# A decoder's narrow attention: score matmuls over 72 stack rows, no zero fill of the rest, and the position table behind the splits

## The chip, the cores and the metric

The kernel runs on one core of a Trainium2 chip (trn2). The metric is the device time of one execution in microseconds; a kernel's time is the median of its runs. The profile is one execution recorded instruction by instruction. The engines are TensorE (PE; its weight loads stand apart as PEld), VectorE (DVE), ScalarE (ACT), GpSimd (POOL) and SyncE (SP), which here only issues DMAs.

## The reference

The whole is a decoder of two layers on `x` (4 batches of 512 tokens, width 128) with a context of 77 tokens per batch. Each layer is a self attention, a cross attention and a mixture of experts, each with a residual and a layer norm. The change touches the first two attentions of layer one, with 16 heads of 8 columns:

```python
q = (x @ Wq).reshape(b, s, h, hd).transpose(0, 2, 1, 3)      # k, v alike; hd = 8
dist = jnp.clip(jnp.abs(r[None, :] - r[:, None]), 0, CLIP)   # CLIP = 16
scores = jnp.einsum('bhqd,bhkd->bhqk', q, k) * rel_emb[dist]
scores = jnp.where(causal, -jnp.inf, scores)
attn = jax.nn.softmax(scores / np.sqrt(hd), axis=-1)
ctx = jnp.einsum('bhqk,bhkd->bhqd', attn, v)
x = _layernorm(x + ctx @ Wo + bo)
# cross attention: one key/value head of 8 columns for all 16 query heads
scores = jnp.einsum('bhqd,bkd->bhqk', qp, kp)
```

## The kernel before, in words

The program is a row of blocks with a barrier of all engines between them: an engine enters the next block only when every engine has finished the last. Within a block each engine has its own list of instructions, in the order in which the code writes them, and semaphores tie the lists together. SP's DMAs go out in the order of its list.

**The stacks.** The scores want FP32 precision from BF16 matmuls. So each projected query and key matrix is split into three BF16 parts (`split_parts`: cast, subtract, cast, subtract, cast), and a score is one matmul over 9 x 8 = 72 rows, all pairs of a query part and a key part. The rows of a head lie on the partitions of `QX` and `KX`, which have 128 partitions, two slots (batches, alternating) of 16 heads and 512 tokens. The parts reach them by way of DRAM (`split_parts`, the tensor): an item (batch, query or key) is stored by one DMA of 384 KB (L261), and `load_stacks` brings a batch back by 18 DMAs of 128 KB, 8 rows each (L353).

**The projection block** of the self attention, `narrow_projections`, runs over eight items: batch 0 to 3, in each first the query, then the key. PE projects an item into PSUM (L283) and, with each query, the batch's values (L290). ACT copies the item to `a_FULL`, two buffers (L308). VectorE splits it into `a_PARTS`, four buffers (L185 to L190), and with each query copies the values to `a_VN` (L333). SP stores each item when it is split. Behind item 3 (the key of batch 1) SP waits for the landing of stores 0 and 1 and for the zero fills, and issues the loads of batch 0; then it stores items 4 to 7 and waits until all stores have landed. The loads of batches 1 to 3 are issued in the next block, the causal attention.

**Beside the projections** the block carries work of its caller, in a tuple `Beside`: a load for SP, and a part for each engine. For the self attention, `distance_tables` gives a small load of `rel_emb`, a mask made by POOL, and the position table `a_TAB` made by VectorE: a few set-up operations, then 16 pairs of a compare (L1312) and an add (L1314). Whether VectorE's part stands ahead of the splits or behind them is set by whether the tuple has a part for ACT (`beside.scalar`). Before, it has: `zero_rows` fills rows 64 to 127 of both slots of `KX` on ACT, and on POOL those of `QX`. SP's loads write rows 64 to 71 again.

**The attentions.** `narrow_causal_attention` computes scores over all 128 rows of the stacks (L888); rows 72 to 127 are zero. `narrow_cross` uses the same `QX` with keys in a tile of 96 rows and reads 96 rows (`SROWS`, L1430). Its own projection block (`b_...`) has four items and no zero fill, and its VectorE part stands behind the splits.

Of the kernel before, what the change touches and what calls it, by code (L numbers as in the profile page):

```python
# [8 lines left out]
ACT = mybir.ActivationFunctionType  # L9
AX = mybir.AxisListType  # L10

P = 128
B = 4
S = 512
# [3 lines left out]
KC = 77  # L18
H = 16
HD8 = P // H  # L20
# [3 lines left out]
GROUPS = H // GH  # L24
STEPS = B * GROUPS
CW = P // GH
NPART = 3
SROWS = 96
NE = 8
HID0 = 512  # L30
HID1 = 256
# [167 lines left out]
    c.KX = c.sb("KX", [P, 2 * H, S], BF16, ctx)  # L199


def zero_rows(c, engine, stack, s_rows):

    nc = c.nc
    for slot in range(2):
        rows = stack[64:P, slot * H:(slot + 1) * H, :]
        if stack is c.QX:
            nc.gpsimd.memset(rows, 0.0).then_inc(s_rows, 1)  # L210
            engine.wait_ge(s_rows, slot + 1)
        else:
            some = c.neghalf[64:P, 0:1].rearrange("p (a b) -> p a b", a=1).broadcast_to([P - 64, H, S])
            nc.scalar.activation(rows, some, ACT.Copy, scale=0.0).then_inc(s_rows, 1)


class Beside(NamedTuple):

    load: Callable
# [1 line left out]
    tensor: Callable  # L221
    vector: Callable
    scalar: Callable = None
    s_rows: tuple = None


def narrow_projections(c, tag, own, scratch, QX, KX, s_qx, wq, wk, wv, bq=None, bk=None, bv=None, qscale=1.0,
                       beside=None):

    nc = c.nc
    W = c.sb(f"{tag}_W", [P, 3, P], F32, own)
    BQK = c.sb(f"{tag}_BQK", [P, 2], F32, own)
    BV = c.sb(f"{tag}_BV", [P, P], F32, own)
    FULL = c.sb(f"{tag}_FULL", [P, 2, S], F32, own)
    PARTS = c.sb(f"{tag}_PARTS", [P, STORES, NPART, S], BF16, own)
    kinds = [0] if wk is None else [0, 1]
    items = [(b, w) for b in range(B) for w in kinds]
    s_w, s_bias, s_proj, s_full, s_split, s_v, s_vn = (  # L240
        c.sem(f"{tag}_p{n}") for n in ("w", "bias", "proj", "full", "split", "v", "vn"))
    s_store = [c.sem(f"{tag}_store{i}") for i in range(STORES)]
    weights = [w for w in (wq, wk, wv) if w is not None]
    biases = [w for w in (bq, bk, bv) if w is not None]

    with nc.Block() as block:
        @block.sync
        def _(sp):
            for i, w in enumerate((wq, wk, wv)):
                if w is not None:  # L250
                    sp.dma_start(W[:, i, :], w).then_inc(s_w, 16)
            for i, v in enumerate((bq, bk)):
                if v is not None:
                    sp.dma_start(BQK[:, i:i + 1], col(v)).then_inc(s_w, 16)
            if bv is not None:
                sp.dma_start(BV[:, :], row(bv)).then_inc(s_w, 16)
            if beside:
                beside.load(sp)
            for i, (b, w) in enumerate(items):
                sp.wait_ge(s_split, SPLIT_OPS * (i + 1))  # L260
                sp.dma_start(scratch[b, w], PARTS[:, i % STORES]).then_inc(s_store[i % STORES], 16)  # L261
                if w == kinds[-1] and b == 1:
                    for k in range(len(kinds)):
                        sp.wait_ge(s_store[k], 16)
                    if beside and beside.s_rows:
                        for rows in beside.s_rows:
                            sp.wait_ge(rows, 2)
                    load_stacks(nc, sp, scratch, 0, QX, KX, s_qx)
            for i in range(STORES):
                sp.wait_ge(s_store[i], 16 * (len(items) // STORES))  # L270

        @block.gpsimd
        def _(pool):
            if beside:
                beside.pool(pool)

        @block.tensor
        def _(pe):
            pe.wait_ge(s_w, 16 * (len(weights) + len(biases)))
            for i, (b, w) in enumerate(items):  # L280
                if i >= 2:
                    pe.wait_ge(s_full, i - 1)
                nc.tensor.matmul(c.ps_s[:, i % 2, :], W[:, w, :], c.XT[:, b * S:(b + 1) * S],  # L283
                                 start=True, stop=True).then_inc(s_proj, 1)
                if w == 0 and wv is not None:
                    if b >= 2:
                        pe.wait_ge(s_vn, b - 1)
                    for m in range(QT):
                        n = b * QT + m
                        last = nc.tensor.matmul(c.ps_t[:, b % 2, m * P:(m + 1) * P], c.XT[:, n * P:(n + 1) * P],  # L290
                                                W[:, 2, :], start=True, stop=True)
                    last.then_inc(s_v, 1)
            if beside:
                beside.tensor(pe)

        @block.scalar
        def _(act):
            if beside and beside.scalar:
                beside.scalar(act)
            if bq is not None:  # L300
                act.wait_ge(s_bias, 1)
            for i, (b, w) in enumerate(items):
                act.wait_ge(s_proj, i + 1)
                if i >= 2:
                    act.wait_ge(s_split, SPLIT_OPS * (i - 1))
                scale = qscale if w == 0 else 1.0
                if (bq, bk)[w] is None:
                    ins = nc.scalar.activation(FULL[:, i % 2, :], c.ps_s[:, i % 2, :], ACT.Copy, scale=scale)  # L308
                else:
                    ins = nc.scalar.activation(FULL[:, i % 2, :], c.ps_s[:, i % 2, :], ACT.Identity,  # L310
                                               bias=BQK[:, w:w + 1], scale=scale)
                ins.then_inc(s_full, 1)

        @block.vector
        def _(dve):
            if beside and beside.scalar:
                beside.vector(dve)
            chain = Chain(s_split)
            dve.wait_ge(s_w, 16 * (len(weights) + len(biases)))
            if bq is not None:  # L320
                nc.vector.tensor_scalar(BQK[:, 0:1], BQK[:, 0:1], qscale, None, ALU.mult).then_inc(s_bias, 1)
            for i, (b, w) in enumerate(items):
                dve.wait_ge(s_full, i + 1)
                if i >= STORES:
                    dve.wait_ge(s_store[i % STORES], 16 * (i // STORES))
                part = lambda j: PARTS[:, i % STORES, j, :]
                split_parts(nc, dve, chain, FULL[:, i % 2, :], part)
                if w == 0 and wv is not None:
                    dve.wait_ge(s_v, b + 1)
                    dst = c.VN[:, b * QT:(b + 1) * QT, :]  # L330
                    src = c.ps_t[:, b % 2, :].rearrange("p (m d) -> p m d", m=QT)
                    if bv is None:
                        nc.vector.tensor_copy(dst, src).then_inc(s_vn, 1)  # L333
                    else:
                        nc.vector.tensor_tensor(dst, src, BV[:, :].rearrange("p (a d) -> p a d", a=1).broadcast_to([P, QT, P]),
                                                ALU.add).then_inc(s_vn, 1)
            if beside and not beside.scalar:
                beside.vector(dve)
# [521 lines left out]
def narrow_causal_attention(c, tag, own, QX, KX, scratch, s_qx, causal):  # L860
# [5 lines left out]
    nc = c.nc  # L866
# [10 lines left out]
    keys = lambda qt: (qt + 1) * P  # L877

    def score_pair(pe, t, j, pair, first):
# [5 lines left out]
            pe.wait_ge(maxed, 2 * (n - 1) + pair + 1)  # L885
        head = (t % (2 * GROUPS)) * GH + j
        for qt in (2 * pair, 2 * pair + 1):
            last = nc.tensor.matmul(c.ps_s[:, qt, 0:keys(qt)], QX[:, bass.ds(head, 1), qt * P:(qt + 1) * P],  # L888
                                    KX[:, bass.ds(head, 1), 0:keys(qt)], start=True, stop=True)
        last.then_inc(scores, 1)  # L890

    def turn(pe, t, j, qt, first):
# [383 lines left out]
def distance_tables(c, rel, TAB, MASK, own):  # L1276


    nc = c.nc
# [3 lines left out]
    T = c.sb("rel_T", [P, QT * P - near], F32, own)  # L1283
    E = c.sb("rel_E", [P, CLIP + 1], F32, own)
    s_e, s_iota, s_chain = (c.sem(f"rel_{n}") for n in ("e", "iota", "chain"))
    s_rows = c.sem("rel_query_rows"), c.sem("rel_key_rows")

    def load(sp):
        sp.dma_start(E[:, :], row(rel)).then_inc(s_e, 16)
# [1 line left out]
    def pool_part(pool):  # L1291
# [3 lines left out]
        pool.wait_ge(s_iota, 2)  # L1295
        nc.gpsimd.affine_select(out=MASK[:, :], in_=MASK[:, :], compare_op=ALU.is_ge, fill=MASKED,
                                base=0, pattern=[[-1, P]], channel_multiplier=1).then_inc(s_iota, 1)
        pool.wait_ge(s_iota, 3)
        zero_rows(c, pool, c.QX, s_rows[0])

    def vector_part(dve):
        chain = Chain(s_chain)
# [8 lines left out]
        for r in range(CLIP):  # L1311
# [2 lines left out]
            chain.inc(nc.vector.tensor_tensor(TAB[:, near:], TAB[:, near:], T[:, :], ALU.add))  # L1314
            chain.wait(dve)

    return Beside(load, pool_part, lambda pe: None, vector_part,
                  lambda act: zero_rows(c, act, c.KX, s_rows[1]), s_rows)


def narrow_self_attention(c, tag, wq, wk, wv, scratch, rel):
# [83 lines left out]
def narrow_cross(c, tag, own, QX, KX, VB, scratch, s_qx):  # L1405
# [16 lines left out]
    def score(pe, t, j, first):  # L1422
# [4 lines left out]
            pe.wait_ge(lessened, n - NK + 1)  # L1427
        head = (t % (2 * GROUPS)) * GH + j
        for qt in range(QT):
            last = nc.tensor.matmul(c.ps_s[:, j, qt * KC:(qt + 1) * KC], QX[0:SROWS, bass.ds(head, 1), qt * P:(qt + 1) * P],  # L1430
                                    KX[:, bass.ds(t // GROUPS, 1), :], start=True, stop=True)
        last.then_inc(scores, 1)

    with nc.Block() as block:
# [1233 lines left out]
```

## Time and profile before

| | us |
|---|---|
| median of 3 runs | 2125.24 |
| lowest and highest run | 2123.16, 2125.57 |
| span of the profiled execution, first to last instruction | 2118.3 |
| the profiled execution's own time | not listed apart from its span; the median lies 6.9 above the span |
| PE busy | 1782.2 (84%) |
| VectorE busy | 1268.8 (60%) |
| ACT busy | 1016.8 (48%) |
| POOL busy | 143.0 (7%) |

The shares are means over all stages of the program; the stage of the change is a small part of it, and what it waits for is read from its own stretch of the timeline.

### The profile page before, as it was taken

The numbers are of one execution on the slowest core, as the hardware profiler recorded it, in microseconds if no ns is written. First come the engines' busy times: TensorE is split into PE (matmuls) and PEld (weight loads), VectorE is DVE, ScalarE is ACT, GpSimd is POOL, SyncE is SP. The second block draws the span as 40 slices with busy tenths as digits, with TensorE's granted clock in tenths as the row PEclk, the third lists the DMA queues.
The fourth block names the chain that finished last, engine by engine and source line by source line (L and its number), as shares of the span: only waits on it lengthen the run. The fifth ranks groups of instructions, "written<-read, shape, count | busy, mean of one in ns | idle before, by whom it ended". The sixth has DMA issues, their size and how long they took to land. (4 is left out here: it accounts for less than half of the span.)

```text
span 2118.3 us, 31066 instructions
## 1 busy us (share of the span) xinstructions
PE 1782.2 (84%) x9935; PEld 982.5 (46%) x9958; DVE 1268.8 (60%) x3981; ACT 1016.8 (48%) x2074; POOL 143.0 (7%) x228
## 2 busy tenths in 40 slices
PE   4177777486599899979999499999999989979997
PEld 2044444254232222247777144544545455656664
DVE  7398886564555566523333686677666745765445
ACT  3188884264025555534333277667566733332221
POOL 2000001100300000000000200000000002330000
PEclk7599998598579999989999699999999998999999
DMA  1533400430000000010000200000000000000000
GB/s 56 83 43 40 45 0 3 70 51 10 0 1 1 2 1 1 1 31 21 17 14 11 80 1 1 1 1 1 1 1 1 1 1 3 1 8 16 23 15 28
DMA packets 46253, 36.27 MB, mean 17 GB/s; under 512 B 11733, under 2 KB 42682, under 8 KB 46138
## 3 DMA queue, kind: packets, MB, share of 16 engines
q1 hardware_dynamic: 46137, 34.80, 9.1%
q8 instruction: 65, 1.06, 0.2%
q14 instruction: 51, 0.41, 0.1%
HBM read 28.86 MB, written 5.77 MB: 16 GB/s over the span
## 5 line engine op out<-in xcount | busy, mean ns | idle before, releaser
L765 DVE TENSOR_REDUCE c_NM<-ps_s 128x1 f32<-128x512 f32 x256 | 168.0, 686 | 124.5 <-PE ps_s L587 124.4
L1780 ACT ACTIVATE d_PT<-ps_t 128x512 f32<-128x512 f32 x256 | 150.6, 589 | 105.4 <-PE ps_t L1696 105.4
L1771 ACT ACTIVATE d_PR<-d_PR,d_NM 128x512 f32<-128x512 f32 x256 | 184.1, 719 | 32.8 <-DVE d_NM L1842 32.8
L2582 DVE SCALAR_TENSOR_TENSOR X<-ps_t,GATE,X 128x128 f32<-128x128 f32 x272 | 76.7, 345 | 185.0 <-PE ps_t L2507 184.9
L587 PE MATMUL ps_s<-c_KG,c_QG 32*128 32x512 f32 x512 | 184.4, 677 | 0.8 <-DVE c_NM L765 0.8
L993 ACT ACTIVATE a_PR<-a_PR,a_NM 128x128 f32<-128x128 f32 (+3 forms) x256 | 130.0, 556 | 78.2 <-DVE a_NM L974 78.2
L1842 DVE CUSTOM_DVE_ANT_0 d_PR<-ps_s,d_BH 128x512 f32<-128x512 f32 x256 | 165.4, 684 | 0.3 <-PE ps_s L1687 0.2
L903 PE MATMUL ps_t<-ident,a_PR 128*128 128x128 f32 x640 | 116.1, 291 | 50.1 <-ACT a_PT L917 37.5
L604 PE MATMUL ps_t<-c_QG,c_KG 32*128 32x512 f32 x340 | 151.3, 637 | 1.3 <-ACT c_PT L707 1.3
L2544 ACT ACTIVATE f_HT<-ps_s,f_BE 128x512 f32<-128x512 f32 x128 | 87.9, 687 | 129.0 <-PE ps_s L2497 128.3
L707 ACT ACTIVATE c_PT<-ps_t 128x512 f32<-128x512 f32 x170 | 98.8, 598 | 101.4 <-PE ps_t L604 61.6
L1687 PE MATMUL ps_s<-d_K,d_Q 64*128 64x512 f32 x512 | 145.2, 644 | 1.3 <-DVE d_NM L1842 1.3
L1696 PEld LDWEIGHTS ps_t<-ident,d_PR 128*128 128x128 f32 x1024 | 116.8, 141 | 61.2 <-issue 32.5
L1696 PE MATMUL ps_t<-ident,d_PR 128*128 128x128 f32 x1024 | 135.3, 275 | 4.4 <-DVE d_PR L1852 4.3
L1709 PE MATMUL ps_v<-d_PT,d_VB 128*64 128x512 f32 x512 | 137.4, 617 | 0.9 <-DVE d_CT L1860 0.9
L2497 PE MATMUL ps_s<-XT,g_W 128*128 128x512 f32 x288 | 132.1, 602 | 1.5 <-DVE g_HT L2561 1.5
L2507 PEld LDWEIGHTS ps_t<-f_W,f_HT 128*128 128x128 f32 x1024 | 119.2, 192 | 14.8 <-issue 14.4
L2507 PE MATMUL ps_t<-f_W,f_HT 128*128 128x128 f32 x1024 | 119.3, 275 | 0.0
L2497 PE MATMUL ps_s<-XT,f_W 128*128 128x512 f32 x256 | 118.0, 605 | 0.4 <-DMA f_W<-in_L_ffn_w 0.4
L1852 DVE TENSOR_SCALAR d_PR<-d_PR,d_RDEN 128x512 f32<-128x512 f32 x256 | 113.0, 484 | 4.6
L903 PEld LDWEIGHTS ps_t<-ident,a_PR 128*128 128x128 f32 x640 | 70.8, 142 | 96.1 <-ACT a_PT L917 47.9
L2542 ACT ACTIVATE g_GT<-ps_s 128x512 f32<-128x512 f32 x72 | 43.0, 598 | 141.8 <-PE ps_s L2497 141.8
(339 smaller groups left out, 3140.7 us busy)
## 6 DMA issues: line engine op xcount, KB each, us to landing
QX<-split_parts SPq DMA_DIRECT2D x72, 128.0 KB
KX<-split_parts SPq DMA_DIRECT2D x36, 128.0 KB
f_W<-in_L_ffn_w SPq DMA_DIRECT2D x16, 256.0 KB, 3.1
split_parts<-a_PARTS SPq DMA_DIRECT2D x8, 384.0 KB, 10.4
g_W<-in_L_ffn_w SPq DMA_DIRECT2D x24, 128.0 KB, 2.3
split_parts<-b_PARTS SPq DMA_DIRECT2D x4, 384.0 KB, 10.3
X<-in_x SPq DMA_DIRECT2D x4, 256.0 KB
c_QG<-c_NMT SPq DMA_DIRECT2D x64, 2.0 KB
```

The lines of the kernel that those rows point to most:

```text
L587: nc.tensor.matmul(MBANKS[m % 3], QG[head(j, CW), u % 3, qt * P:(qt + 1) * P], KG[head(j, CW), u % 3, :], start=True, stop=True).then_inc( ...
L604: nc.tensor.matmul(KBANKS[m % 3], KG[head(j, CW), t % 3, kt * P:(kt + 1) * P], QG[head(j, CW), t % 3, :], start=True, stop=True).then_inc( ...
L765: nc.vector.tensor_reduce(NM[:, u % 2, j, qt:qt + 1], MBANKS[m % 3], AX.X, ALU.max, negate=True).then_inc(s_max, 1)
L903: last = nc.tensor.transpose(c.ps_t[:, qt % 2, kt * P:(kt + 1) * P], PR[:, j % 2, qt, kt * P:(kt + 1) * P], c.ident[:, :])
L1687: mm = nc.tensor.matmul(c.ps_s[:, 2 * (n % 2) + e, :], Q[half(e), g % 2, qt * P:(qt + 1) * P], K[half(e), g % 2, :], start=True, stop=True)
L1696: mm = nc.tensor.transpose(c.ps_t[:, e, kt * P:(kt + 1) * P], PR[:, n % RING, e, kt * P:(kt + 1) * P], c.ident[:, :])
L1709: mm = nc.tensor.matmul(c.ps_v[half(e), :], VB[:, g % 2, kt, half(e)], PT[:, g % 2, e, kt, :], start=(kt == 0), stop=(kt == QT - 1))
L1771: nc.scalar.activation(PR[:, n % RING, e, :], PR[:, n % RING, e, :], ACT.Exp, scale=-1.0, bias=NM[:, n % RING, e:e + 1], accum_out=DEN[:, ...
L1780: nc.scalar.activation(PT[:, g % 2, e, :, qt * P:(qt + 1) * P], c.ps_t[:, e, :].rearrange("p (k q) -> p k q", q=P), ACT.Copy).then_inc(tak ...
L1842: nc.vector.tensor_tensor_reduce(out=PR[:, n % RING, e, :], in0=c.ps_s[:, 2 * (n % 2) + e, :], in1=BH[:, 2 * p + e, S - P - qt * P:2 * S - ...
L2497: nc.tensor.matmul(c.ps_s[:, ch, :], W[:, (ch % CH) * P:(ch % CH + 1) * P], c.XT[:, b * S:(b + 1) * S], start=True, stop=True).then_inc(s_ ...
L2507: mm = nc.tensor.matmul(c.ps_t[:, b % 2, q * P:(q + 1) * P], HT[:, b % 2, ch, q * P:(q + 1) * P], W2[i][:, ch, :], start=(ch == 0), stop=( ...
```

## The change

Four edits. `zero_rows` and the two semaphores of the fills are taken out, with SP's waits on them. The causal scores read rows 0 to 71 of both stacks in place of 128, and the cross scores 72 rows in place of 96. `distance_tables` has no part for ACT any more; by the rule above, VectorE's part, the table, thereby moves from ahead of the splits to behind them.

```diff
+STACKED = NPART * NPART * HD8
...
-def zero_rows(c, engine, stack, s_rows):
-    nc = c.nc
-    for slot in range(2):
-        rows = stack[64:P, slot * H:(slot + 1) * H, :]
-        if stack is c.QX:
-            nc.gpsimd.memset(rows, 0.0).then_inc(s_rows, 1)
-            engine.wait_ge(s_rows, slot + 1)
-        else:
-            some = c.neghalf[64:P, 0:1].rearrange("p (a b) -> p a b", a=1).broadcast_to([P - 64, H, S])
-            nc.scalar.activation(rows, some, ACT.Copy, scale=0.0).then_inc(s_rows, 1)
...
                     for k in range(len(kinds)):
                         sp.wait_ge(s_store[k], 16)
-                    if beside and beside.s_rows:
-                        for rows in beside.s_rows:
-                            sp.wait_ge(rows, 2)
                     load_stacks(nc, sp, scratch, 0, QX, KX, s_qx)
...
-            last = nc.tensor.matmul(c.ps_s[:, qt, 0:keys(qt)], QX[:, bass.ds(head, 1), qt * P:(qt + 1) * P],
-                                    KX[:, bass.ds(head, 1), 0:keys(qt)], start=True, stop=True)
+            last = nc.tensor.matmul(c.ps_s[:, qt, 0:keys(qt)], QX[0:STACKED, bass.ds(head, 1), qt * P:(qt + 1) * P],
+                                    KX[0:STACKED, bass.ds(head, 1), 0:keys(qt)], start=True, stop=True)
...
-        pool.wait_ge(s_iota, 3)
-        zero_rows(c, pool, c.QX, s_rows[0])
...
-    return Beside(load, pool_part, lambda pe: None, vector_part,
-                  lambda act: zero_rows(c, act, c.KX, s_rows[1]), s_rows)
+    return Beside(load, pool_part, lambda pe: None, vector_part)
...
-            last = nc.tensor.matmul(c.ps_s[:, j, qt * KC:(qt + 1) * KC], QX[0:SROWS, bass.ds(head, 1), qt * P:(qt + 1) * P],
-                                    KX[:, bass.ds(t // GROUPS, 1), :], start=True, stop=True)
+            last = nc.tensor.matmul(c.ps_s[:, j, qt * KC:(qt + 1) * KC], QX[0:STACKED, bass.ds(head, 1), qt * P:(qt + 1) * P],
+                                    KX[0:STACKED, bass.ds(t // GROUPS, 1), :], start=True, stop=True)
```

In the lists of instructions a row is a line of the code, an operation, what it writes and reads, the semaphores that it waits for and how often it stands in a row. Lines of the changed kernel lie about 20 lower.

VectorE, start of the projection block, before: the table's first operations, and the step from its last pair to the first split (`a_pfull` is ACT's copy, `rel_chain` the table's own chain).

```order
L314 UNCONDITIONAL_BRANCH [waits barrier_Pool_Activation_PE_DVE_SP_release]
L1305 TENSOR_SCALAR rel_E<-rel_E 128x17 [waits rel_iota,rel_e]
L1306 CAST rel_D<-rel_DI 128x144
L1308 COPY a_TAB<-rel_E 128x368 [waits rel_chain]
...
L1314 TENSOR_TENSOR a_TAB<-a_TAB,rel_T 128x144 [waits rel_chain]
L185 CAST a_PARTS<-a_FULL 128x512 [waits a_pfull,a_pw,rel_chain]
L188 TENSOR_TENSOR a_FULL<-a_FULL,a_PARTS 128x512 [waits a_psplit]
```

The same place of the changed kernel, and the step from the last split to the table, which is now the end of VectorE's list in this block.

```order
L296 UNCONDITIONAL_BRANCH [waits barrier_Pool_Activation_PE_DVE_SP_release]
L186 CAST a_PARTS<-a_FULL 128x512 [waits a_pfull,a_pw]
L189 TENSOR_TENSOR a_FULL<-a_FULL,a_PARTS 128x512 [waits a_psplit]
...
L191 CAST a_PARTS<-a_FULL 128x512 [waits a_psplit]
L1284 TENSOR_SCALAR rel_E<-rel_E 128x17 [waits rel_iota,rel_e,a_psplit]
L1285 CAST rel_D<-rel_DI 128x144
L1287 COPY a_TAB<-rel_E 128x368 [waits rel_chain]
...
L231 UNCONDITIONAL_BRANCH [waits rel_chain]
```

The 36 operations of the table have moved from ahead of the first split to behind the last one; the first split no longer stands behind `rel_chain`.

ACT, the projection block, before: the fill of `KX` stands ahead of the eight copies.

```order
L296 UNCONDITIONAL_BRANCH [waits barrier_Pool_Activation_PE_DVE_SP_release]
L214 ACT_TABLE_LOAD
L214 ACTIVATE KX<-neghalf 64x8192 x2
L308 ACTIVATE a_FULL<-ps_s 128x512 [waits a_pproj] x2
L308 ACTIVATE a_FULL<-ps_s 128x512 [waits a_psplit,a_pproj] x6
```

ACT, the same block of the changed kernel.

```order
L278 UNCONDITIONAL_BRANCH [waits barrier_Pool_Activation_PE_DVE_SP_release]
L290 ACT_TABLE_LOAD
L290 ACTIVATE a_FULL<-ps_s 128x512 [waits a_pproj] x2
L290 ACTIVATE a_FULL<-ps_s 128x512 [waits a_psplit,a_pproj] x6
L231 UNCONDITIONAL_BRANCH
```

The two fills are gone and the table load of ACT's function keeps its place at the head, ahead of the first wait. On POOL the two fills of `QX` are gone as well; SP's list differs in one row only, the first load, which waited for `rel_query_rows`, `rel_key_rows` and two stores and now waits for the two stores.

## Rows read from the trace of the kernel before

**Rows 1.** The head of the profile's page.
```profile
span 2118.3 us, 31066 instructions
```

**Rows 2.** Timeline, 12 to 120 us: start, length (us), engine, line, operation.
```profile
13.44 13.90 POOL L210 MEMSET QX<- 64x8192 bf16 x2
13.72 13.94 ACT L214 ACTIVATE KX<-neghalf 64x8192 bf16<-64x8192 f32 x2
15.35 1.97 PE L283 MATMUL ps_s<-XT,a_W 128*128 128x512 f32 x2 [3.79 <-DMA a_W<-in_L_attn_Wv]
...
16.39 4.00 DVE L1305 TENSOR_SCALAR rel_E<-rel_E 128x17 f32<-128x17 f32 x1 [4.23 <-DMA rel_E<-in_L_attn_rel_emb]
...
17.11 1.91 PE L290 MATMUL ps_t<-a_W,XT 128*128 128x128 f32 x8
...
20.50 7.05 DVE L1308 COPY a_TAB<-rel_E 128x368 f32<-128x368 f32 x1
...
27.68 1.09 ACT L308 ACTIVATE a_FULL<-ps_s 128x512 f32<-128x512 f32 x2
27.78 0.29 DVE L1312 TENSOR_SCALAR rel_T<-rel_D,rel_E 128x144 f32<-128x144 f32 x1
...
38.20 0.31 DVE L1314 TENSOR_TENSOR a_TAB<-a_TAB,rel_T 128x144 f32<-128x144 f32 x1
38.55 0.43 DVE L185 CAST a_PARTS<-a_FULL 128x512 bf16<-128x512 f32 x1
...
51.59 0.29 SPq L353 DMA_DIRECT2D QX<-split_parts  x1
...
63.17 0.43 DVE L190 CAST a_PARTS<-a_FULL 128x512 bf16<-128x512 f32 x1
...
76.10 4.89 SPq L261 DMA_DIRECT2D split_parts<-a_PARTS  x4
98.55 0.29 SPq L353 DMA_DIRECT2D QX<-split_parts  x1
...
119.18 1.99 SPq L353 DMA_DIRECT2D KX<-split_parts  x1
```

**Rows 3.** Waits of SP's queue, 10 to 100 us: total, times, longest.
```profile
SPq L270 <- DMA split_parts<-a_PARTS: 17.0, 2, 16.2
```

**Rows 4.** Stretches: length; busy us of PE, PEld, DVE, ACT, POOL; PE clock, DMA, GB/s.
```profile
63.60:98.50 34.90, 0.00 (x0) 0.00 (x0) 0.00 (x1) 0.00 (x0) 0.00 (x0) 0.50 0.60 94
98.50:349.00 250.50, 195.97 (x1449) 108.81 (x1472) 218.07 (x1248) 207.13 (x464) 12.68 (x64) 0.98 0.26 29
410.00:505.00 95.00, 79.74 (x680) 53.13 (x680) 63.34 (x155) 64.29 (x139) 6.32 (x16) 0.90 0.30 38
640.00:1000.00 360.00, 325.86 (x1885) 131.45 (x1878) 184.07 (x372) 171.12 (x317) 13.13 (x16) 0.97 0.03 7
```

**Rows 5.** Timeline of the second attention's projection block, 378 to 382 us.
```profile
378.24 6.62 PE L283 MATMUL ps_s<-XT,b_W 128*128 128x512 f32 x8 [3.66 <-DMA b_BQK<-in_L_xattn_bq]
380.42 0.69 ACT L310 ACTIVATE b_FULL<-ps_s,b_BQK 128x512 f32<-128x512 f32 x1 [5.20 <-PE ps_s L283]
381.14 0.43 DVE L185 CAST b_PARTS<-b_FULL 128x512 bf16<-128x512 f32 x1 [2.76 <-ACT b_FULL L310]
```

**Rows 6.** Lines of the matmuls: ns min/median/max, first and last start; then a page row.
```profile
L888 PEld LDWEIGHTS ps_s<-KX,QX x256: 95/96/151, 98.6 to 337.5; 128*128 x96, 128*128 128x128 bf16 x32
L888 PE MATMUL ps_s<-KX,QX x233: 216/280/634, 98.6 to 337.7; 128*128 x87, 128*128 128x256 bf16 x9, 128*128 128x128 bf16 x7, 128*128 128x384 bf16 x7
L1430 PEld LDWEIGHTS ps_s<-b_KX,QX x256: 95/98/152, 410.3 to 503.8; 96*128 x96, 96*128 96x128 bf16 x32
L1430 PE MATMUL ps_s<-b_KX,QX x256: 196/201/273, 410.3 to 503.8; 96*128 x96, 96*128 96x77 bf16 x32
L587 PE MATMUL ps_s<-c_KG,c_QG x512: 587/588/1217, 577.2 to 889.3; 32*128 32x512 f32 x171
L903 PEld LDWEIGHTS ps_t<-ident,a_PR 128*128 128x128 f32 x640 | 70.8, 142 | 96.1 <-ACT a_PT L917 47.9
```

More of the change, by code:

```diff
@@ L223 @@
     scalar: Callable = None
-    s_rows: tuple = None
 def narrow_projections(c, tag, own, scratch, QX, KX, s_qx, wq, wk, wv, bq=None, bk=None, bv=None, qscale=1.0,
@@ L1285, in distance_tables @@
     s_e, s_iota, s_chain = (c.sem(f"rel_{n}") for n in ("e", "iota", "chain"))
-    s_rows = c.sem("rel_query_rows"), c.sem("rel_key_rows")
     def load(sp):
```

## The prediction

> **What bounds the kernel now.** I read the head of the profile's page first: the profiled execution spans 2118.3 us [rows 1]. Its own total is not listed; the median of the runs is 2125.24 us, 6.9 us more, which I count as what lies around the span. The change touches layer one alone, so I then read that part of the timeline in order of time [rows 2] and ask in each stretch what ends last.
>
> The projection block begins at 12.4 us. Two engines start with zero fills: POOL writes the upper half of QX from 13.44 for 13.90 us, ACT that of KX from 13.72 for 13.94 us [rows 2]. PE needs neither: it begins the first projection at 15.35. ACT, which must copy that result out of PSUM, does so only at 27.68, right behind its zero fill. VectorE is later still: it builds the position table from 16.39 to 38.51 (last row at 38.20, 0.31 us), and only at 38.55 begins the first split [rows 2]. So the wait that ends last at the first split is VectorE's own table, with ACT's fill some 10 us behind it as the next cause. From there VectorE splits without a gap until 63.60.
>
> The splits aren't the block's end. SP stores four split items, waits for the landing of the first two, issues the 18 stack loads of batch 0 from 51.59 to 76.10, then four more stores from 76.10 to 80.99, and then waits 16.2 us for the last of them to land [rows 2, 3]. The next block starts at 98.55. In its last 34.9 us no compute engine does anything, while the DMA engines are 60% busy at 94 GB/s [rows 4]. The chain of this block is therefore: table, four items split, 18 loads, four stores, landing. It has one thread, and all of it hangs on when the first split starts.
>
> **What the change does to that chain.** It has three parts.
>
> *The table goes behind the splits.* VectorE's first instruction in the block is now the first split, which waits for the first copied projection. *The zero fills go.* ACT then waits for nothing but PE. I take the new start of the first split in two ways. By adding up: the first projection runs from 15.35 to 17.32 (1.97 us, both records), the copy out of PSUM is half of 1.09 us, thus 0.55 [rows 2], and two handovers lie between; without these it is 17.87. By likeness: the second attention layer's block has no fill and keeps its operand work behind the splits already, so it runs the order that the change makes. There PE starts at 378.24, ACT at 380.42 with 0.69 us, and the first split at 381.14, 2.90 us behind PE's start [rows 5]; ACT's copy with a bias costs it about 0.14 us more. That gives 15.35 + 2.90 - 0.14 = 18.1. I take 18.15 and keep 17.9 and 18.25 as ends. The shift is 38.55 - 18.15 = **20.4 us**.
>
> Does all else keep up when it is no longer waiting ready? VectorE's eight items with their four copies of values take 63.60 - 38.55 = 25.05 us, 6.3 us for a batch (two items and a copy). PE needs at most 1.97 us for a projection and 1.91 us for the value products of a batch [rows 2], 5.85 us a batch, and ACT 0.6 us a copy, so VectorE stays the pace. From first split to first load it is 51.59 - 38.55 = 13.0 us, so the first load goes at 31.2. The later splits wait for the landing of earlier stores before they reuse a buffer; those intervals move as a whole, so nothing new waits there.
>
> *SP's two waits on the fills go.* They cost nothing before: the fills ended at 27.7, and SP reached that wait at 51.5. SP issues the same 18 loads and eight stores, in the same order. From first load to next block took 98.55 - 51.59 = 47.0 us. Nothing in it but DMA changes its pace. A bound on that pace: the 18 loads of batch 1, with no store beside them, are issued from 98.55 to 121.17, in 22.6 us [rows 2], against 24.5 us here. I keep 47.0, and 1.9 us to either side as ends. The next block should start at 31.2 + 47.0 = 78.2.
>
> *What the moved table costs now.* It starts at 18.15 + 25.05 = 43.2. If its first operations were as dear as they are in the trace (4.00 and 7.05 us beside POOL's fill, on tiles 17 and 368 columns wide, where 144 columns take 0.3 us later), it would again take 22.1 us and end at 65.3. Without the fill the sixteen pairs alone, from 27.78 to 38.51, are 10.7 us, so it ends no earlier than 53.9. Both are before 78.2: the landing of the stores hides it, by at least 12.9 us. Only VectorE's share of the block's closing barrier waits for it. Without that cover it would cost its whole 10.7 to 22.1 us.
>
> *Fewer rows in the score matmuls.* 256 matmuls with 128 rows and 256 with 96 rows now read 72. The weight loads of the two kinds take 96 and 98 ns (medians), both over 128 columns; the matmuls 216 ns at the least for 128 moving columns and 196 at the least for 77 [rows 6]. Going from 128 to 96 rows therefore neither gains nor costs, and 72 lies next to 96. I take nothing. The ends: 0, and the weight load of an FP32 tile, 142 ns [rows 6], for each: 44 to 46 ns x 512 = 23 us if each lay on the path.
>
> A rule to weigh there: the Trainium skill (TensorE: Matmul & The Clock Gate, Weight-path perf modes) says that fast weight load is on when the number of weights is 128 and the type is not FP32. Read as a count of rows, it would put the 72-row loads at the slow price and the time at about 2128; read as a count of columns, it changes nothing, and the row of 96-row loads, which are as quick as those of 128, agrees with the columns.
>
> **The sum.** Start of the first split -20.4, loads and stores 0, table 0 (hidden), rows 0: span 2118.3 - 20.4 = 2097.9, with the 6.9 us around it **2104.8 us**, 0.96% less.
>
> **The rivals.**
> - *Part of the gain is given back on the DMA side.* If the loads or stores, starting earlier, take longer, the block's end moves by less. For it speaks that DMA is what ends the block, and that it is nowhere idle between 51.59 and the end. Against it: the same transfers in the same order, and three-quarters of that stretch has no other engine at work. With 1.9 us lost it gives 2106.7; with three times that, 2110.5.
> - *72 rows are a slower form.* 40 ns on each of 512 matmuls eat up the whole gain. With the 23 us above the time is 2128, no change by measure; half on the path gives 2116. Against it stands the 96-row form.
> - *The clock falls (slower than before).* If PE with 72 rows at work were granted its lower level through both attention stages, matmuls would take 1217 instead of 588 ns, 2.07 times as long, as the longest and the median of the 32-row form show [rows 6]. PE's 195.97 us of the causal stage would become 406, where the stage has 250.5 us, and the 79.74 us of the cross stage 165, where there are 95 [rows 4]: 155 + 70 us more, thus 2330. It decides from 20.4 us of lost time on, 7.4% of these 276 us if all of it is on the path. Against it: the stage around 640 to 1000 us, whose score matmuls have 32 rows, is granted 0.97, and the 96-row stage 0.90, the causal one 0.98 [rows 4, 6]; the clock doesn't follow the rows.
> - *The change does nothing.* If something other than table and fill held the first split, the block would end at 98.55 and the time stay at 2125. The rows leave no such thing: PE stands ready at 17.3.
>
> **How the numbers follow.** About 0.2% (4.3 us) is what a measurement can tell here. The forecast as it stands 0.88; part given back 0.06; 72 rows slower 0.03, half of it still faster; clock 0.01; nothing 0.02. Faster 0.96, same 0.03, slower 0.01. Range: the start of the split is known to 0.3 us and the DMA stretch to 1.9 us; the three runs of before differ by 2.4 us, of which I allow 1.5 to either side. That gives 2101 to 2109, with the longer arm to the side on which the gain shrinks.
>
> **What would show it.** In the changed profile the first split should start near 18 us, the first load near 31, the last split end near 43, the table lie between 43 and 65 with its first operations far below 4 us, and the causal stage start near 78, its length 250 us as before. The weight loads of the 72-row matmuls should stay at 95 to 98 ns, and the clock of that stage near 0.98. The prediction is wrong if the first load comes at 31 but the next block later than 80 (the DMA side), if VectorE shows gaps between the splits (PE or ACT too slow), or if the causal stage grows.

## The result: 2110.86 us, and the profile after

| | median us | lowest to highest | runs |
|---|---|---|---|
| before | 2125.24 | 2122.00 to 2127.12 | 5 |
| changed | 2110.86 | 2104.45 to 2116.26 | 5 |

The ratio is 0.9934, 95% interval 0.9916 to 0.9951: 14.4 us less by the medians, where 20.4 were forecast; 2110.86 lies above the range's end of 2109. The direction was right. Measured twice more beside the experiments, the changed kernel had medians of 2104.73 and 2103.74, both within the range. Its 16 runs together: mean 2107.3, median 2105.2, 2101.10 to 2116.26. All 52 runs of before: mean 2124.3, median 2124.2, 2118.94 to 2132.40. So the forecast value is within the kernel's own spread, which was far wider than I allowed; by the means the gain is 17.0 us, with a standard error of 1.3, still short of 20.4. The first five runs lie higher than the rest, by chance as far as the runs tell: their mean is 2110.3, that of the eleven others 2105.9.

The profiled execution of the changed kernel took 2111.16 us with a span of 2109.4; 1.8 us lie around a span, not 6.9. That of before, with its span of 2118.3, thus took about 2120.1 and was one of the quick ones. The two profiles differ by 8.9 us only.

First the block of the change, in the timeline of the changed kernel (start, length, engine, line, operation; compare [rows 2]):

```profile
15.75 2.08 PE L265 MATMUL ps_s<-XT,a_W 128*128 128x512 f32 x2 [3.83 <-DMA a_W<-in_L_attn_Wv]
17.86 0.60 ACT L290 ACTIVATE a_FULL<-ps_s 128x512 f32<-128x512 f32 x1 [3.80 <-PE ps_s L265]
18.57 0.43 DVE L186 CAST a_PARTS<-a_FULL 128x512 bf16<-128x512 f32 x1 [6.05 <-ACT a_FULL L290]
...
31.52 0.29 SPq L335 DMA_DIRECT2D QX<-split_parts  x1
...
43.18 0.43 DVE L191 CAST a_PARTS<-a_FULL 128x512 bf16<-128x512 f32 x1
43.64 0.18 DVE L1284 TENSOR_SCALAR rel_E<-rel_E 128x17 f32<-128x17 f32 x1
...
43.99 0.35 DVE L1287 COPY a_TAB<-rel_E 128x368 f32<-128x368 f32 x1
...
55.01 0.31 DVE L1293 TENSOR_TENSOR a_TAB<-a_TAB,rel_T 128x144 f32<-128x144 f32 x1
...
57.45 4.80 SPq L246 DMA_DIRECT2D split_parts<-a_PARTS  x4
79.84 0.29 SPq L335 DMA_DIRECT2D QX<-split_parts  x1
```

ACT starts as soon as PE has projected, the first split at 18.57 in place of 38.55, the first load at 31.52 in place of 51.59, and the table ends at 55.32, 24 us ahead of the next block at 79.84. In before that block began at 98.55, so the lead here is 18.7 us. SP still waits 16.2 us at the end for the last store, as in [rows 3]:

```profile
SPq L252 <- DMA split_parts<-a_PARTS: 17.1, 2, 16.2
```

Then the two attention stages (columns as in [rows 4]: length, busy us of PE, PEld, DVE, ACT, POOL, granted PE clock, DMA, GB/s). The granted clock is a share of full speed: 1.00 is the level of 2.4 GHz, 0.50 that of 1.2 GHz, and a value between them is a mean over time. The causal stage is taken from its first score matmul to the first DMA of the block behind it, 98.6 to 349.5 in before, the cross stage from its first score matmul alike. Of before:

```profile
98.60:349.50 250.90, 195.95 (x1449) 108.76 (x1472) 218.26 (x1248) 207.13 (x464) 12.65 (x64) 0.98 0.25 29
410.30:515.30 105.00, 83.76 (x704) 54.95 (x704) 65.27 (x160) 67.24 (x144) 6.47 (x17) 0.91 0.28 38
```

And of the changed kernel:

```profile
79.80:337.40 257.60, 209.62 (x1472) 114.22 (x1472) 218.35 (x1248) 207.03 (x464) 12.67 (x64) 0.94 0.25 28
398.30:505.10 106.80, 86.27 (x704) 56.85 (x704) 65.25 (x160) 67.30 (x144) 6.51 (x17) 0.87 0.27 37
```

Here the lead goes: 6.7 us in the causal stage and 1.8 in the cross stage, and 0.9 in the part behind it up to the experts; behind that it changes by 0.3 us at most from stage to stage, to 8.9 at the end. VectorE and ACT did the same work in the same busy time. PE was busy longer, 209.6 us for 196.0, at a clock of 0.94 for 0.98. In before the clock rose from the 1.2 to the 2.4 GHz level 9.1 us behind the stage's first matmul and stayed there to its end. In the changed kernel it rose after 22.1 us and fell three times more, at 35.8 and 52.8 us and, in the last steps, at 250.8, each time for 3.4 us. Instruction by instruction, ACT's lead over before is lost just there: 18.7 us at the stage's start, 16.7 when the clock has risen, 15.1 behind the first fall, 13.6 behind the second; then 13.6 to 13.7 through 190 us without a fall, and 12.1 behind the third. So the late rise cost 2.0 us and each fall about 1.5.

The score matmuls themselves are no slower, as these lines of the causal and the cross scores show (ns min/median/max; compare [rows 6]). Their median of 327 for 280 is no sign of it: before lacks 23 of 256 records, and in e9 below, with 96 rows and all records, it is 327 too.

```profile
L870 PEld LDWEIGHTS ps_s<-KX,QX x256: 95/96/151, 79.8 to 323.8; 72*128 x96, 72*128 72x128 bf16 x32
L870 PE MATMUL ps_s<-KX,QX x256: 216/327/634, 79.9 to 324.0; 72*128 x96, 72*128 72x128 bf16 x16, 72*128 72x384 bf16 x16
L1408 PEld LDWEIGHTS ps_s<-b_KX,QX x256: 95/98/153, 398.4 to 493.8; 72*128 x96, 72*128 72x128 bf16 x32
```

### The profile page after: what moved, and what is told of

The parts are those of the page before. It is cut to its first block and busy times, and to the rows that moved or that the text cites. A ratio compares the mean times of both kernels' runs of the same rounds, so it can differ in the third digit from the quotient of the medians.

```text
span 2109.4 us, 31083 instructions
## 1 busy us (share of the span) xinstructions
PE 1793.6 (85%) x9958; PEld 986.4 (47%) x9958; DVE 1257.7 (60%) x3981; ACT 1002.5 (48%) x2072; POOL 129.1 (6%) x226
## 5 line engine op out<-in xcount | busy, mean ns | idle before, releaser
L885 PEld LDWEIGHTS ps_t<-ident,a_PR 128*128 128x128 f32 x640 | 74.2, 147 | 93.5 <-ACT a_PT L899 47.9
```

What stands on the lines that cost most here:

```text
L885: last = nc.tensor.transpose(c.ps_t[:, qt % 2, kt * P:(kt + 1) * P], PR[:, j % 2, qt, kt * P:(kt + 1) * P], c.ident[:, :])
```

## The experiments

**Theories.** A: PE's clock is granted later and falls more often because its score matmuls read fewer rows. B: the late clock was an accident of one execution, which strikes any kernel. In the last kernels B has become B': what the 32-row kernel (e5) showed belongs to that form alone, and from 65 rows on the count doesn't matter. "Before" is measured anew on the same chip beside each group of kernels; the rows shown are the stretches of causal and cross stage, as above. All times at the lower level below are summed from the changes of the granted clock in the traces.

### The changed kernel again (e1, e12)

No edit.

> The changed kernel once more, beside the next three. Theory A (rows): PE's clock is granted later and falls more often when the score matmuls read 72 rows; the time is again near 2111 us, the runs spread by some 10 us, and the causal stage (from its first score matmul to its end) is near 256 us against 250.5 before. Theory B (chance): the late clock of the profiled execution was an accident of one execution; 2111 us is then the time with more or less luck, 2105 to 2116, and the causal stage is anywhere from 250 to 256 us.

Measured 2104.73 us (2101.10 to 2116.14, 6 runs), ratio 0.9910 [0.9887, 0.9933] to a before of 2123.53. The profiled execution was the slowest of them, 2116.14:

```profile
79.10:344.60 265.50, 215.66 (x1472) 115.92 (x1472) 218.02 (x1248) 207.70 (x464) 12.66 (x64) 0.92 0.25 27
404.70:508.10 103.40, 82.09 (x704) 53.63 (x704) 64.87 (x160) 67.06 (x144) 6.49 (x17) 0.93 0.29 38
```

The median came 6 us under the first one, but the causal stage took 265.5 us, more than either theory allowed, with 45 us at the lower level. Between 48.5 and 133.9 us of the stage the clock fell six times, 17.06 us apart. The stage's steps (four heads) of that execution show why in such a row. One step ahead of the falls, three with one, and a later one without (columns as above):

```profile
111.50:126.90 15.40, 12.26 (x95) 6.68 (x93) 13.80 (x81) 12.98 (x31) 0.81 (x4) 1.00 0.24 29
126.90:143.80 16.90, 13.67 (x91) 7.14 (x89) 13.10 (x75) 13.02 (x31) 0.81 (x4) 0.90 0.23 26
143.80:160.80 17.00, 14.20 (x95) 7.75 (x95) 14.16 (x84) 13.05 (x31) 0.81 (x4) 0.90 0.58 59
160.80:177.70 16.90, 13.77 (x91) 7.11 (x89) 13.07 (x75) 12.94 (x30) 0.81 (x4) 0.90 0.49 55
271.00:286.40 15.40, 12.57 (x93) 6.70 (x92) 13.63 (x79) 12.95 (x30) 0.82 (x5) 1.00 0.00 0
```

A step takes 15.4 us at full clock and 16.9 to 17.0 with a fall in it, nearly the distance of the falls. So the next fall finds the next step at about the same place, and they come in series. That reading fits the spread of 2101 to 2116 us, and it is argued from this pattern, not tested apart.

> The changed kernel a third time, on the same chip as these three. Theory A: 2105 to 2111 us, causal stage 255 to 266 us, runs spread over some 10 us. Theory B': the same time, with the causal stage as in the kernels with 128 rows, 250 to 254 us.

Measured 2103.74 us (2103.40 to 2106.60, 5 runs), ratio 0.9902 [0.9885, 0.9920]:

```profile
78.90:334.20 255.30, 207.29 (x1472) 112.99 (x1472) 218.53 (x1248) 207.08 (x464) 12.63 (x64) 0.95 0.26 28
```

The clock rose after 23.7 us and did not fall until the stage's last steps. The stage is in A's range and out of that of B'; the time is 1.3 us under what both said.

### Only the rows, in the order of before (e2, e9, e5)

Both score matmuls read the first `STACKED` rows of the stacks, 72 in e2, 96 in e9 and 32 in e5; the fills, the table and the order stay as in the kernel before. The cut of e2 at the causal scores (the cross scores alike):

```diff
+STACKED = NPART * NPART * HD8
...
-            last = nc.tensor.matmul(c.ps_s[:, qt, 0:keys(qt)], QX[:, bass.ds(head, 1), qt * P:(qt + 1) * P],
-                                    KX[:, bass.ds(head, 1), 0:keys(qt)], start=True, stop=True)
+            last = nc.tensor.matmul(c.ps_s[:, qt, 0:keys(qt)], QX[0:STACKED, bass.ds(head, 1), qt * P:(qt + 1) * P],
+                                    KX[0:STACKED, bass.ds(head, 1), 0:keys(qt)], start=True, stop=True)
```

> The kernel before, with nothing changed but the rows that the score matmuls read (72 in both attentions, zero fills and table as before). Theory A (rows): slower than before by 4 to 6 us, near 2130, with the clock rising later than 9 us after the causal stage's start and dips behind it, and the first score matmul at 98.5 us as before. Theory B (chance): the same as before, 2125 us within 0.2%.

Measured 2128.70 us (2120.85 to 2139.22, 12 runs) beside 2123.53, ratio 1.0018 [0.9999, 1.0037].

```profile
99.60:360.20 260.60, 212.61 (x1472) 115.46 (x1472) 218.31 (x1248) 207.09 (x464) 12.64 (x64) 0.93 0.24 28
422.20:526.10 103.90, 82.02 (x704) 53.61 (x704) 64.90 (x160) 67.00 (x144) 6.43 (x17) 0.93 0.26 38
```

The causal stage got 9.7 us longer with nothing changed but the rows; the clock rose after 21.7 us, fell four times and once more in the last steps. By the runs alone the interval just touches 1; against all 52 runs of before the means differ by 4.2 us, with a standard error of 1.7. The clock is plainer than the time, and it is on record for every run, as a mean over the execution. As it has only two levels, this gives each execution's time at the lower one: 371 us in the mean of these 12 runs, 350 in that of the 47 runs of before measured beside the experiments, 21 us more with a standard error of 5. So it is no accident of the profiled execution.

> The kernel before with 96 instead of 128 rows in the causal scores (the cross scores read 96 as before). A point between, for theory A (PE's granted clock follows the rows of its matmuls): the causal stage between the 251 to 253 us seen with 128 rows and the 255 to 265 us with 72, some 253 to 258 us; time 2124 to 2127 us, first score matmul at 98 to 100 us. Theory B' (what the 32-row run showed belongs to its form alone, and from 65 rows on the count doesn't matter): 250 to 253 us and 2124 us.

Measured 2126.45 us (2118.36 to 2138.80, 12 runs) beside 2124.81, ratio 1.0012 [0.9995, 1.0030]. The profiled execution was the quickest of them:

```profile
100.20:351.50 251.30, 201.24 (x1472) 109.59 (x1472) 218.37 (x1248) 207.06 (x464) 12.64 (x64) 0.98 0.27 29
```

The clock rose after 12.3 us and did not fall. In the profile 96 rows are as 128, below A's range, but one quick execution proves little. The times don't settle it either: the mean is 2.1 us above that of before, with a standard error of 1.8. The clock of the 12 runs says more: 353 us at the lower level for 350 in before (standard error 4.6), and 17 us less than with 72 rows (6.3). So in the clock 96 rows are as 128 and 72 are not.

> The kernel before, but the score matmuls of both attentions read only 32 of the stack rows; it leaves out the other 40 rows of the sum, so its scores are not the reference's. It is the row count overdone. Theory A (rows): the clock rises still later or falls in most groups of the causal stage, which takes over 260 us against 250.9 with 128 rows and 260.6 in the 72-row run; time 2135 us or more. Theory B (chance): 2124 us within 0.3%, the causal stage 250 to 257 us.

Measured 2198.41 us (2194.21 to 2203.77, 5 runs) beside 2124.33, ratio 1.0348 [1.0326, 1.0371].

```profile
100.30:377.70 277.40, 242.90 (x1472) 117.33 (x1472) 219.13 (x1248) 208.74 (x464) 12.61 (x64) 0.85 0.25 26
438.70:584.70 146.00, 137.19 (x704) 79.04 (x704) 67.34 (x160) 68.18 (x144) 6.45 (x17) 0.52 0.21 27
```

The causal score matmuls of the same execution (ns min/median/max):

```profile
L889 PE MATMUL ps_s<-KX,QX x256: 211/331/629, 100.3 to 364.6; 32*128 x96, 32*128 32x128 bf16 x16, 32*128 32x384 bf16 x16
```

This is the plainest result of the study. The same instructions, in the same number, take 74 us more. In the causal stage the clock fell once in almost every step; in the cross stage it stayed at 1.2 GHz for 139 of 146 us, with PE busy 94% of the time. VectorE's and ACT's busy times are unchanged to 2.1 us. And one 32-row matmul is not slower than one of 128 rows at the same clock (211 ns at the least, 216 in [rows 6]). The Trainium skill (TensorE: Matmul & The Clock Gate, Why this matters for your kernels) says that a matmul of 32 rows takes the same time as one of 128; this run agrees for the single matmul at full clock, and shows that a stage of them doesn't. That the row count can move the clock is thereby shown; whether the effect belongs to 32 rows alone is what e2 and e9 above answer, and the next kernels ask again in the new order.

### Zero rows back, or PE kept at work, in the order of the changed kernel (e3, e4, e6, e7)

The fills come back where engines idle: slot 0 (batches 0 and 2) in the set-up block, slot 1 (batches 1 and 3) behind the splits of the self attention. `zero_keys` writes zeros to rows 64 to 127 of one slot of `KX` on ACT; for this the stacks are made ahead of the set-up block. e3 has 128 rows in the causal and 96 in the cross stage, e4 72 and 96.

```diff
                 nc.gpsimd.memset(c.neghalf[:, :], -0.5).then_inc(made, 1)
+                pool.wait_ge(made, 3)
+                nc.gpsimd.memset(c.QX[64:P, 0:H, :], 0.0)
+            @block.scalar
+            def _(act):
+                act.wait_ge(made, 3)
+                zero_keys(c, 0)
...
+                pool.wait_ge(s_split, SPLIT_OPS * len(items))
+                nc.gpsimd.memset(QX[64:P, H:2 * H, :], 0.0)
...
                 ins.then_inc(s_full, 1)
+            if wk is not None:
+                zero_keys(c, 1)
```

> The changed kernel's order (table behind the splits, no fill ahead of them), with 128 and 96 rows read again, and the zero fills put where engines idle: slot 0 during the set-up block, slot 1 behind the splits. Theory A (rows): the block's whole gain of 18.7 us arrives, 2106 us, some 4 to 6 us less than the changed kernel; the causal stage is 250.5 us and the clock rises within 10 us of its start. Theory B (chance): the same as the changed kernel, 2111 us within 0.2%.

Measured 2106.57 us (2101.08 to 2110.08, 6 runs), ratio 0.9917 [0.9897, 0.9936].

```profile
77.70:331.00 253.30, 198.54 (x1449) 109.30 (x1472) 217.92 (x1248) 206.82 (x464) 12.64 (x64) 0.97 0.26 28
392.10:494.90 102.80, 81.40 (x704) 53.70 (x704) 65.04 (x160) 66.83 (x144) 6.49 (x17) 0.93 0.29 38
```

The next block starts at 77.7, so the fills cost nothing here. The clock rose after 7.5 us, fell once at 48.5 and once in the last steps. The time is A's, but beside 2104.73 for the changed kernel measured with it, it isn't less: that the two are the same is what B said.

> As the third, but the causal scores read 72 rows and only the cross scores 96. Theory A (rows): the causal stage loses its 5 us as in the changed kernel, the cross stage does not lose its 2 us: near 2109 to 2110 us, between the third and the changed kernel. Theory B (chance): 2111 us within 0.2%, as all kernels with this order.

Measured 2106.48 us (2104.58 to 2107.09, 5 runs), ratio 0.9914 [0.9894, 0.9934].

```profile
78.30:333.00 254.70, 206.77 (x1472) 112.94 (x1472) 218.29 (x1248) 207.01 (x464) 12.67 (x64) 0.95 0.27 28
```

The clock rose after 22.7 us, then stayed to the last steps: the late rise without the falls. The time is 2.5 us below A's and 4.5 below B's and tells nothing between them. e3 and e4 differ in the rows of the causal scores alone, and their times are the same: the means differ by 0.5 us with a standard error of 1.5.

For the next two, PE repeats a projection into an unused bank through its wait for the stores.

```diff
                 beside.tensor(pe)
+            if wk is not None:
+                spare = lambda: nc.tensor.matmul(c.ps_s[:, 2, :], W[:, 0, :], c.XT[:, 0:S], start=True, stop=True)
+                for _ in range(44):
+                    spare()
+                pe.wait_ge(s_qx, 2 * STACK_LOADS * 16)
+                spare()
+                for i in range(3):
+                    pe.wait_ge(s_store[i], 32)
+                    spare()
```

> The changed kernel (72 rows), and PE repeats a projection into an unused PSUM bank, 44 times behind its last one and 4 times paced by the landings, so that it works through the wait for the stores and enters the causal stage at the full clock. Both theories say that the late rise at the stage's start goes (it cost about 2 us in the profile of the changed kernel: its lead fell from 18.7 to 16.7 us). Theory A (rows): the falls within the stage stay, so 2103 to 2107 us and still a wide spread. Theory B (chance): what was lost was the start, 2101 to 2104 us.

Measured 2106.85 us (2101.09 to 2114.22, 6 runs), ratio 0.9920 [0.9898, 0.9941].

```profile
79.90:340.40 260.50, 211.36 (x1472) 115.08 (x1472) 218.52 (x1248) 207.15 (x464) 12.63 (x64) 0.93 0.26 28
```

> The third kernel (128 and 96 rows, fills where engines idle) with the same repeated projections. Theory A (rows): 2 us below the third kernel and 2 to 4 below the 72-row kernel with them: 2101 to 2104 us, few falls in the causal stage. Theory B (chance): the same as the 72-row kernel with repeated projections, within 0.1%.

Measured 2104.41 us (2102.30 to 2109.90, 6 runs), ratio 0.9914 [0.9896, 0.9933].

```profile
79.40:330.10 250.70, 198.22 (x1472) 108.08 (x1472) 218.25 (x1248) 206.97 (x464) 12.62 (x64) 0.99 0.27 29
```

e6 is the changed kernel with the repeated projections, e7 is e3 with them, so they differ in the rows of both attentions and in the fills, which lie outside the causal stage. Both enter the stage at full clock and both lose it 4.5 to 5.2 us later. With 128 rows it is back at 8.6 us and stays; with 72 it is back at 21.6, falls four times more and once in the last steps. By time, 2.4 us between them with overlapping intervals, the pair decides nothing; in the traces, one execution of each, it is on A's side. That the late rise would go with 72 rows, which both theories expected, was wrong: the warm start didn't last.

### More matmuls of 72 rows (e8)

```diff
-        for qt in (2 * pair, 2 * pair + 1):
+        for qt in (2 * pair, 2 * pair, 2 * pair + 1):
```

> The changed kernel, with the first score matmul of each pair of the causal stage issued twice (the same result again; 128 runs of it more, about 0.1 us each). PE has more to do and less of a pause between. Theory A (rows): what 72 rows took from PE's activity comes back in part, so the falls of the clock within the causal stage become fewer; the added work costs 0 to 6 us, the falls that go give up to 5 us: 2103 to 2110 us with a smaller spread. Theory B (chance): falls as often as before; only the added work shows, 2111 to 2117 us against 2105 to 2111.

Measured 2112.98 us (2105.47 to 2125.23, 8 runs), ratio 0.9945 [0.9924, 0.9966]; the profiled execution was the slowest:

```profile
79.10:351.80 272.70, 232.55 (x1600) 130.35 (x1600) 218.62 (x1248) 208.04 (x464) 12.62 (x64) 0.89 0.24 27
```

A's expectation here failed: the time is in B's range, and the clock fell in twelve steps in a row. PE was busy 85% of the stage, more than the 78% of before at 0.98, and had the lower clock (in part it was busy longer for that reason). So more 72-row matmuls aren't a cure here, and PE's busy share alone does not tell the clock.

### 128 rows through the cross attention too (e10, e11)

```diff
-SROWS = 96
+SROWS = P
```

> The third kernel with 128 in place of 96 rows through the cross attention as well (keys, scores and value products; the added rows are zero). Theory A: the cross stage, 102 to 107 us with 96 or 72 rows and 146 with 32, gets shorter by up to 8 us, since its clock was at the lower level in a sixth of the time; 2098 to 2105 us. Theory B': 103 us as with 96 rows, 2106 us.

Measured 2100.09 us (2095.50 to 2111.07, 6 runs), ratio 0.9888 [0.9862, 0.9913].

```profile
77.90:329.90 252.00, 200.73 (x1472) 108.44 (x1472) 218.19 (x1248) 206.97 (x464) 12.64 (x64) 0.98 0.27 29
391.70:492.30 100.60, 79.62 (x704) 52.88 (x704) 64.80 (x160) 66.70 (x144) 6.54 (x17) 0.96 0.32 39
```

> The same with PE repeating a projection through the wait ahead of the causal stage. Theory A: the sum of both, 2097 to 2103 us, the fastest of all, and a spread below 8 us. Theory B': as the seventh run, 2104 to 2105 us.

Measured 2101.70 us (2094.79 to 2111.12, 6 runs), ratio 0.9893 [0.9869, 0.9916].

```profile
81.10:331.80 250.70, 198.34 (x1472) 108.17 (x1472) 218.28 (x1248) 206.97 (x464) 12.63 (x64) 0.99 0.27 29
393.10:493.00 99.90, 79.83 (x704) 53.06 (x704) 64.82 (x160) 66.71 (x144) 6.54 (x17) 0.96 0.29 39
```

`SROWS` sets more than the rows of the cross scores: the keys' split and the value products read them too. Both times are in A's range, but e11 isn't faster than e10, and its runs spread by 16 us and not 8. The cross stage took 100.6 and 99.9 us, against 100.5 to 105.0 in the five profiles with 96 rows, so a gain of 2 to 3 us in the mean is not clear of their spread. By time the twelve runs are 3.7 us below the twelve of e3 and e7, which have 96 rows there, with a standard error of 1.8: it is likely, and not settled, that these zero rows shorten the cross stage. The repeated projections give back what they gain: the next block starts at 81.1 for 77.9. The twelve runs of these two have a mean of 2101.7 us, 5.5 below the changed kernel's sixteen, with a standard error of 2.0: the version with zero rows throughout is the fastest of the study.

### All profiles side by side

| rows, causal | causal stage us | of it at the lower level |
|---|---|---|
| 128: before, e3, e10 | 250.9, 253.3, 252.0 | 9.1, 14.4, 10.2 |
| 128, PE kept at work ahead: e7, e11 | 250.7, 250.7 | 3.4, 3.4 |
| 96: e9 | 251.3 | 12.3 |
| 72: changed, e1, e12, e2, e4 | 257.6, 265.5, 255.3, 260.6, 254.7 | 32.3, 45.1, 27.1, 38.7, 26.1 |
| 72, PE kept at work ahead: e6 | 260.5 | 34.1 |
| 72, one score in two twice: e8 | 272.7 | 57.3 |
| 32: e5 | 277.4 | 85.9 |

No execution with 72 rows has less than 26 us at the lower level, none with 96 or 128 more than 14.4. With the clocks of all runs of e2 and e9, and with e5, that settles A for the causal stage: the row count of the score matmuls moves the clock that PE is granted there. How it does so is not shown. What it costs in time is less firm. In the order of before it is the 4.2 us of e2; in the new order no pair shows it clear of noise (0.5 us between e4 and e3, 2.2 between e6 and e7, 1.6 between the changed kernel and e3, with standard errors of 1.5 to 2.3). For the cross stage 96 and 72 rows are not told apart (100.5 to 105.0 us and 102.7 to 106.8).

## Why the prediction missed

**The block: right.** First split forecast at 18.15 and seen at 18.57 (above its end of 18.25, as the set-up before it ended 0.4 us later), first load 31.2 and 31.52, last split end 43.2 and 43.61, table between 43 and 53.9 to 65.3 and seen from 43.64 to 55.32, next block 78.2 and 79.84. From first load to next block it took 48.3 us for 47.0, within the 1.9 allowed. Counted from PE's first projection the first split came after 2.8 us in every profile of the new order, after 23.2 to 23.3 in the old one: the 20.4 us of the forecast. Over the seven profiles with this order and no repeated projections the causal stage starts at 78.7 us in the mean (77.7 to 79.8), over the four with the old order at 99.7 (98.6 to 100.3): 21.0 us, against 20.4.

**The table's price: right, and the trace now shows why it had looked dear.** The operations that took 4.00 and 7.05 us beside POOL's fill [rows 2] take 0.18 and 0.35 us without it. They had ended within 0.2 us of the two halves of that fill (20.39 and 27.55, the fill's halves at about 20.4 and 27.3), and ahead of the ends of ACT's two (20.74 and 27.66). The Trainium skill (SBUF — State Buffer, Who interferes with whom) states that a VectorE instruction in a two-port mode contends with GpSimd for a shared port pair, which whoever issues first holds for the whole instruction, and that copies, casts and tensor-scalar operations can enter such a mode. These rows agree; in which mode the operations ran they do not show.

**"Fewer rows in the score matmuls: I take nothing": wrong.** This is the step that failed. The reason given was the length of single weight loads and matmuls, and these did stay. What changed was the clock between them, and no row on a single instruction can show that. The sum had 0 for this term. It cost 6.7 us in the causal stage of the profiled execution, which is the sign of being wrong that the prediction named ("if the causal stage grows"); over the runs, in the order of before, 4.2 us with a standard error of 1.7 (e2). The block's 21.0 less these 4.2 make 16.8, and the means over all runs differ by 17.0; so close an agreement is luck, given the standard errors of 1.7 and 1.3. The rest of the way to 2110.86 is put down to the chance of five runs.

**The rival with the clock: dismissed on a wrong reading.** It stood at 0.01, as an all-or-nothing fall worth 225 us, because a later stage with 32-row score matmuls holds 0.97. "The clock doesn't follow the rows" compared stages with different work: in that one PE is busy 326 of 360 us [rows 4] and its other matmuls are of other shapes. In the same stage with only the rows changed, it does follow them. The form it took is one in between: in the profiles of the kernels with 72 rows and no further work for PE, 17 to 36 us more at the lower level in the causal stage than the 9.1 of before.

**The spread: taken too small.** Three runs within 2.4 us gave a margin of 1.5 to either side; 52 runs of before span 13.5 us and 16 of the changed kernel 15.2.

The rivals with slower DMA, slower weight loads and no effect are out. From first load to first score matmul the four profiles of the old order took 47.0 to 48.7 us (mean 47.9), the seven of the new one 46.6 to 48.4 (47.6). The causal weight loads have a median of 96 ns, as before, and the lead at the block's end is 18.7 us. The 6.9 us around the span were wrong too, but they fall out of the difference: before's median and its profiled execution were two executions, and the profiled one was quick.

## What to carry to other kernels

A step that only fewer rows of a matmul make "free" can be paid for in the clock: before a row count is cut, compare the granted clock of the same stage at two counts, over several executions. Rows of zeros that another engine fills while it idles may be worth more than leaving them out. And what a margin for the runs' spread should be is read from many runs, since a few may agree by chance.

## What was not expected of the hardware

The granted clock followed the number of rows that matmuls read, with equal columns and equal work on the other engines: 0.97 to 0.99 of full speed in the causal stage with 96 or 128 rows, 0.92 to 0.95 with 72 (0.89 where one score in two was repeated), 0.85 with 32, and 0.52 in the cross stage with 32 where PE was busy 94% of the time. Between 128 and 72 rows, the rows that made the difference held zeros. The clock's falls came in series, 17.06 us apart, where a step with a fall takes about as long.
